# Message sums carried through PSUM and a node stage in one pass, in a two-layer graph network

**Profiler page.** How to read it: one execution, slowest core, us unless ns; L and a number is a source line. 1 busy time by engine, 2 the same in 40 slices (tenths; PEclk the granted TensorE clock), 3 DMA queues, 4 the chain that set the end, 5 groups by cost and what they waited for, 6 DMA issues and landing times. The chain is left out here.

```text
span 1373.0 us, 29774 instructions
## 1 busy us (share of the span) xinstructions
PE 1069.8 (78%) x8076; PEld 955.3 (70%) x8076; DVE 1088.3 (79%) x2198; ACT 818.5 (60%) x2284; POOL 911.3 (66%) x898
## 2 busy tenths in 40 slices
PE   6576798698788688669978888888788888878760
PEld 4365697588678687557667777777678777777740
DVE  8887788888887566656468888888988898898866
ACT  4260497389379658504567666666666666666416
POOL 0677777777777777730276777777777777777304
PEclk9695699999989999899989999999998999999875
DMA  2111333334333444411223333333333333333001
GB/s 69 37 49 51 108 109 111 111 96 120 108 97 112 118 133 134 132 36 46 62 69 103 101 100 99 97 99 99 100 96 97 98 97 98 100 102 90 24 1 47
DMA packets 154724, 122.11 MB, mean 89 GB/s; under 512 B 19931, under 2 KB 139960, under 8 KB 154568
## 3 DMA queue, kind: packets, MB, share of 16 engines
q1 hardware_dynamic: 126888, 63.47, 16.2%
q0 software_dynamic: 27680, 56.74, 15.0%
HBM read 116.90 MB, written 3.24 MB: 88 GB/s over the span
## 5 line engine op out<-in xcount | busy, mean ns | idle before, releaser
L488 POOL DMA_INDIRECT gathered<-in_x,row_idx x416 | 431.0, 1036 | 156.7 <-issue 124.4
L1435 POOL DMA_INDIRECT xl<-xl_rows,src_idx x429 | 438.5, 1022 | 142.2 <-issue 128.3
L1713 PE MATMUL ps_cs<-w_e,attr_t 128*125 128x128 f32 x904 | 184.8, 288 | 0.0
L1714 PE MATMUL ps_cs<-src_sum,onehot_ct 128*125 x904 | 184.3, 288 | 0.0
L499 ACT ACTIVATE apart<-column,dst_lo 125x128 f32<-125x128 f32 x452 | 143.9, 389 | 21.7 <-DVE dst_lo L860 14.7
L1015 PE MATMUL ps_g<-gathered,onehot_s 128*128 x1040 | 154.6, 296 | 0.0
L1448 ACT ACTIVATE apart<-column,dst_lo 125x128 f32<-125x128 f32 x452 | 144.2, 395 | 5.4 <-PEq L1140 5.3
L1713 PEld LDWEIGHTS ps_cs<-w_e,attr_t 128*125 128x125 f32 x904 | 146.4, 203 | 0.0
L1714 PEld LDWEIGHTS ps_cs<-src_sum,onehot_ct 128*125 128x125 f32 x904 | 145.8, 203 | 0.0
L1015 PEld LDWEIGHTS ps_g<-gathered,onehot_s 128*128 128x128 f32 x1040 | 141.5, 210 | 5.0 <-issue 0.2
L738 DVE TENSOR_TENSOR src_sum<-src_sum,ps_g 128x516 f32 x130 | 89.5, 688 | 66.7 <-PE ps_g L1015 56.6
(11 more groups left out here) (325 smaller groups left out, 2286.8 us busy)
## 6 DMA issues: line engine op xcount, KB each, us to landing
attr<-in_ea SPq DMA_DIRECT2D x452, 62.5 KB
attr_c<-in_ea SPq DMA_DIRECT2D x452, 62.5 KB
xl<-xl_rows,src_idx POOLq DMA_INDIRECT x449, 3.2
gathered<-in_x,row_idx POOLq DMA_INDIRECT x416, 3.4
xl_rows<-x_nodes SPq DMA_DIRECT2D x5, 320.0 KB, 2.5
out<-x SPq DMA_DIRECT2D x4, 320.0 KB
out<-x SPq DMA_DIRECT2D x1, 256.0 KB
gathered<-in_src SPq DMA_DIRECT2D x1, 207.5 KB
```

The lines of the kernel that those rows point to most:

```text
L488: pool.indirect_dma_start(out=rows[:, k % (RING_G * U), 0:P], out_offset=None, in_=a["x"], in_offset=bass.IndirectOffsetOnAxis(ap=row_idx[ ...
L1435: pool.indirect_dma_start(out=xl[off % RING][:, u, :], out_offset=None, in_=m.xl_rows, in_offset=bass.IndirectOffsetOnAxis(ap=m.src_idx[:, ...
L1713: pe.matmul(out, attr_t[off % 2][:, u, :], m.w_e[:], start=True, stop=False)
L1714: mm = pe.matmul(out, onehot_t[off % 2][:, u, :], m.src_sum[:, bass.ds(numbers_of["node", off][u], 1), 0:P], start=False, stop=True)
```

**Timings so far.**

| what | value |
|---|---|
| median of three runs | 1379.99 us |
| the profiled execution's own time, and its span | 1374.87 us, 1373.0 us |
| busy: TensorE / VectorE / ScalarE / GpSimd | 1069.8 / 1088.3 / 818.5 / 911.3 us |
| share of the span | 78% / 79% / 60% / 66% |
| first instruction of the node stage | 615.9 us |
| ScalarE's copy of 128x500 from PSUM (L1459) | 575 ns |
| gathers of the edge stage (L1435): busy, mean of one | 438.5 us, 1022 ns |

**Reference program.**

```python
# layer 0 (x[src] averaged at dst, then a dense layer)
agg = segment_sum(x[src], dst) / (deg[:, None] + 1e-6)
x = layernorm(x + relu(concatenate([x, agg], axis=1) @ W + b))
# layer 1 (attention over the edges and one loop per node, 4 heads of 32)
loop_attr = segment_sum(edge_attr, dst) / maximum(cnt, 1.0)[:, None]
x_l = x @ W_l + b_l
x_r = x @ W_r + b_r
s = leaky_relu(x_l[src_f] + x_r[dst_f] + concatenate([edge_attr, loop_attr]) @ W_e, 0.2)
alpha = softmax over the edges of one target of sum(s * att) per head
out = segment_sum(x_l[src_f] * alpha, dst_f) + bias
x = layernorm(x + out)
```

**Patch.** In the edge stage the sums of a window are no longer added by VectorE: TensorE copies the four node tiles' sums from SBUF into PSUM with the identity in float32, adds the new rows on top of them, and ScalarE copies the result back. The node stage goes over the nodes in one pass: the product with W_l is taken from the rows before they are normalized, with the column means taken out of W_l and W_r, and mean and scale are applied when the product is stored; a second loop makes the products with W_r and W_e. The half of the dense layer that needs only x is computed in the last steps of the first stage. In the loops of the node stage only the new lines are shown; the old ones stand in the kernel above.

```diff
+def carry_window(pe, m, ps, sums, base, width):
+
+
+    for half in range(U // 2):
+        pe.matmul(ps[:, 2 * half:2 * half + 2, 0:width], m.ident[:], sums[:, 2 * half:, :][:, bass.ds(base, 2), :],
+                  start=True, stop=False, skip_group_check=True)
...
+            put("half", [(k,) for k in spread(self.NT + 1, 79, 101, j)], 0.85)
...
+                    elif task == "half":
+                        n = which[0]
+                        act.wait_ge(half_turned, n + 1)
+                        if n < NT:
+                            mm = act.copy(x_t[:], ps_t[:, 0:P])
+                        if n:
+                            mm = act.copy(m.x1[:, n - 1, :], ps_t[:, P:2 * P])
+                        mm.then_inc(half_copied, 1)
...
+            def half_product(n):
+
+                if n == 0:
+                    pe.wait_ge(split_done, 1)
+                    pe.wait_ge(loc_ready, NP)
+                else:
+                    pe.wait_ge(half_copied, n)
+                    pe.matmul(ps_t[:, P:2 * P], x_t[:], m.w0[:, 0, :], start=True, stop=False)
+                    mm = pe.matmul(ps_t[:, P:2 * P], m.ones3[:], m.bias3[:, 0:P], start=False, stop=True)
+                if n < NT:
+                    mm = pe.transpose(ps_t[:, 0:P], m.x[:, n, :], m.ident[:])
+                mm.then_inc(half_turned, 1)
...
+            def add_half(n):
+                dve.wait_ge(product, n + 1)
+                dve.scalar_tensor_tensor(m.x1[:, n, :], ps_p[n % 2][:, 0:D], degree[:, 0, side(n)], m.x1[:, n, :],
+                                         ALU.mult, ALU.add).then_inc(added, 1)
...
+            def end_chunk(c):
+                y = m.x1[:, chunk(c), :]
+                dve.wait_ge(added, (c + 1) * CH)
+                link(dve.scalar_tensor_tensor(y, y, 0.0, m.x[:, chunk(c), :], ALU.max, ALU.add))
+                y_ready[c] = step.n
+                link(dve.tensor_reduce(minus_mean[:, chunk(c)], y, AX.X, ALU.add))
+                centered[c] = step.inc(dve.tensor_scalar(minus_mean[:, chunk(c)], minus_mean[:, chunk(c)], -1.0 / D, None,
+                                                         ALU.mult))
...
+            def store_left(n):
+                dve.wait_ge(left_product, n + 1)
+                dve.scalar_tensor_tensor(m.x[:, n, :], ps_x[n % 2][:, 0:D], rstd[:, side(n)], b_lr[:, 0, :],
+                                         ALU.mult, ALU.add).then_inc(left_stored, 1)
...
+            for i in range(NT + LX + 1):
+                if i < NT:
+                    add_half(i)
+                if i == 1:
+                    dve.wait_ge(rows_ready, 1)
+                    step.inc(dve.tensor_copy(m.att[:], ps_row[:, 0:D]))
+                    step.inc(dve.tensor_copy(m.bias[:], ps_row[:, D:2 * D]))
+                    step.inc(dve.tensor_copy(b_lr[:], ps_row[:, 2 * D:4 * D].rearrange("p (s d) -> p s d", s=2)))
+                if i == 2:
+                    dve.wait_ge(rows_ready, 2)
+                    link(dve.tensor_tensor(w_c[:], m.w_lr[:], ps_x[1][:, 0:2 * D].rearrange("p (s d) -> p s d", s=2),
+                                           ALU.subtract))
+                    weights_ready[0] = step.n
+                if i % CH == CH - 1 and i < NT:
+                    end_chunk(i // CH)
+                if (i - 10) % CH == 0 and 0 <= (i - 10) // CH < NCH:
+                    find_variance((i - 10) // CH)
+                if (i - LX) % CH == 0 and 0 <= (i - LX) // CH < NCH:
+                    find_scale((i - LX) // CH)
+                if 0 <= i - LX < NT:
+                    store_left(i - LX)
+            for n in range(NT):
+                dve.wait_ge(product, NT + n + 1)
+                dve.scalar_tensor_tensor(m.src_sum[:, n, 0:D], ps_p[n % 2][:, 0:D], rstd[:, side(n)], b_lr[:, 1, :],
+                                         ALU.mult, ALU.add).then_inc(added, 1)
+            dve.wait_ge(added, 2 * NT)
+            dve.wait_ge(left_stored, NT)
             for c in range(NCH):
                 s = square[:, chunk(c), :]
-                dve.wait_ge(stored, NT + (c + 1) * CH)
+                dve.wait_ge(squared, NT + (c + 1) * CH)
                 link(dve.tensor_tensor(s, s, m.x[:, chunk(c), :], ALU.add))
                 link(dve.tensor_tensor(s, s, m.src_sum[:, chunk(c), 0:D], ALU.add))
                 link(dve.scalar_tensor_tensor(s, s, SLOPE, s, ALU.mult, ALU.max))
                 link(dve.tensor_tensor(s, s, repeat(m.att[:], 1, CH), ALU.mult))
                 step.inc(dve.tensor_reduce(m.loop_score[:, chunk(c), :], s.rearrange("p n (h c) -> p n h c", h=g.H),
                                            AX.X, ALU.add))
+                dve.wait_ge(sqrt_done, NCH + (c + 1) * CH)
+                step.inc(dve.tensor_tensor(m.x1[:, chunk(c), :], m.x1[:, chunk(c), :], repeat(m.bias[:], 1, CH), ALU.add))
...
+            def square_up(n):
+                if n % CH == 0:
+                    act.wait_ge(steps_sem, centered[n // CH])
+                if n:
+                    act.wait_ge(squared, n)
+                act.activation(deviation[:], m.x1[:, n, :], ACT.Square, bias=minus_mean[:, side(n)],
+                               accum_out=var[:, side(n)]).then_inc(squared, 1)
...
+            for k in range(NT + LB):
+                if k < NT:
+                    act.wait_ge(turned, NT + k + 1)
                     if k >= 4:
+                        act.wait_ge(left_product, NT + k - 3)
+                    act.copy(edge_t[k % 4][:], ps_t[k % 2][:, 0:P]).then_inc(copied, 1)
+                n = k - LB
+                if n >= 0:
+                    if n == 0:
+                        act.wait_ge(steps_sem, degree_ready[0])
+                    act.wait_ge(left_product, NT + n + 1)
+                    act.activation(square[:, n, :], ps_x[n % 2][:, 0:D], ACT.Identity,
+                                   scale=degree[:, 1, side(n)]).then_inc(squared, 1)
+            act.wait_ge(steps_sem, scale_ready[NCH - 1])
+            for n in range(NT):
+                act.activation(m.x1[:, n, :], m.x1[:, n, :], ACT.Identity, bias=shift[:, side(n)],
+                               scale=rstd[:, side(n)]).then_inc(sqrt_done, 1)
...
+            def turn_mean(n):
+                if n >= 2:
+                    pe.wait_ge(copied, n - 1)
+                pe.transpose(ps_t[n % 2][:, 0:P], m.src_sum[:, n, 0:D], m.ident[:]).then_inc(turned, 1)
+
+            def multiply_mean(n):
+                pe.wait_ge(copied, n + 1)
+                if n >= 2:
+                    pe.wait_ge(added, n - 1)
+                pe.matmul(ps_p[n % 2][:, 0:D], mean_t[n % 4][:], m.w0[:, 1, :], start=True, stop=True).then_inc(product, 1)
+
+            def turn_y(n):
+                pe.wait_ge(steps_sem, y_ready[n // CH])
+                if n:
+                    pe.wait_ge(y_copied, n)
+                pe.transpose(ps_y[:, 0:P], m.x1[:, n, :], m.ident[:]).then_inc(y_turned, 1)
+
+            def multiply_y(n):
+                pe.wait_ge(y_copied, n + 1)
+                if n == 0:
+                    pe.wait_ge(steps_sem, weights_ready[0])
+                if n >= 2:
+                    pe.wait_ge(left_stored, n - 1)
+                pe.matmul(ps_x[n % 2][:, 0:D], y_t[:, n, :], w_c[:, 0, :], start=True, stop=True).then_inc(left_product, 1)
+
+            for k in range(NT + LX):
+                if k < NT:
+                    turn_mean(k)
+                if k == 0:
+                    pe.matmul(ps_row[:, 0:2 * D], m.ones_row[:], m.rows[0:1, :, :].rearrange("p c d -> p (c d)"),
+                              start=True, stop=True)
+                    pe.matmul(ps_row[:, 2 * D:4 * D], m.ones3[:], m.bias3[:, D:3 * D], start=True, stop=True).then_inc(
+                        rows_ready, 1)
+                    pe.wait_ge(steps_sem, 1)
+                    pe.matmul(ps_x[1][:, 0:2 * D], average[:], m.w_lr[:].rearrange("p s d -> p (s d)"), start=True,
+                              stop=True).then_inc(rows_ready, 1)
+                if 1 <= k <= NT:
+                    multiply_mean(k - 1)
+                if 0 <= k - LY < NT:
+                    turn_y(k - LY)
+                elif k < LY:
+                    pe.matmul(ps_x[0][:], m.zeros[:, 0:P], m.zeros[:], start=True, stop=True)
+                else:
+                    pe.wait_ge(added, NT)
+                    pe.matmul(ps_p[0][:], m.zeros[:, 0:P], m.zeros[:], start=True, stop=True)
+                if k >= LX:
+                    multiply_y(k - LX)
+            for k in range(NT + LB):
+                if k < NT:
+                    if k >= 2:
+                        pe.wait_ge(copied, NT + k - 1)
+                    pe.transpose(ps_t[k % 2][:, 0:P], m.attr_sum[:, k, 0:D], m.ident[:]).then_inc(turned, 1)
+                    if k >= 2:
+                        pe.wait_ge(added, NT + k - 1)
+                    pe.matmul(ps_p[k % 2][:, 0:D], y_t[:, k, :], w_c[:, 1, :], start=True, stop=True).then_inc(
+                        product, 1)
```

(144 more changed lines are left out.)

78 lines of the change are left out of this document (14 added, 64 removed).

**After the run.** The edit cost 2.0% of the run time.

The changed kernel took 1407.59 us, the median of four runs (1406.17 to 1413.1), against 1378.05 us in the same comparison: a ratio of 1.0199, 95% interval 1.0164 to 1.0234. The span of the profiled execution is 1411.3 us, against 1373.0 us before. That is +38.3 us in this pair of traces, where the medians differ by 29.5.

A forecast was written before the change was run, and what follows sets the result against it. It took GpSimd's gathers as the edge stage's pace, with TensorE paying for the change: 1380 + 17 (edge stage) - 6 (node stage) = 1391 us. It predicted 1390 us, range 1366 to 1411; faster 0.31, within 0.5% 0.22, slower 0.47.

The forecast's parts named there:

- The gathers set the pace before: Edge stage: GpSimd's gathers, 5.3 us a step of four, set the pace, so VectorE's saved 0.71 us buys little.
- The carry costs TensorE 0.7 us a step: Edge stage, TensorE: two float32 matmuls of 272 columns, about 0.95 us, replace two bf16 clears: 0.7 us a step more.
- I guess 0.1 us for the additional table loads: Edge stage, TensorE: the added table loads were guessed to cost 0.1 us a step.
- TensorE's idle time by issue: Edge stage: TensorE's idle time from issue at L1675, 24.7 us, was expected to stay.
- a step 0.15 us longer: Edge stage: net lengthening expected per step, over 113 steps about +17 us.
- 0.34 of wait: Edge stage: TensorE's wait for VectorE at L134, 0.34 us a step, which it can give back.
- Some of the 5% that its clock lacked: Edge stage: TensorE can regain some of its missing clock, up to 0.2 us a step.
- The way to the other side: TensorE gets full clock, stays under 5.3 us a step, only the shorter node stage counts: 1371 us; faster 0.31.
- ScalarE's further copy fits in its idle time: Edge stage: ScalarE's added copy, some 0.62 us, fits in its idle time.
- The node stage gains 6 us: Node stage: the new form takes 89 us against about 95 us, so -6 us.
- the half product in the first stage costs nothing: First stage: the products moved there run beside gathers that set its pace, so nothing was counted.
- 37 rounds of 1.1 us, 27 of 0.8 us and 25 us: Node stage, new form: these rounds plus a VectorE loop no longer overlapped, some 25 us, put at 89 us.

**Why the prediction was right about the direction and wrong about the size.**

It was right that the edge stage gets slower because TensorE becomes its bound, and wrong by more than half of the loss: the 1390 us forecast are 12 us above the 1378.05 us of before, and 29.5 us were measured. The main cause of the measured outcome is a small load that the change puts into TensorE's queue: every third step it reads the places of the next windows from a table into registers. With everything of the change kept but that load (the sums carried in from a fixed place), the kernel took 1364.38 us, 0.9871 (0.9826 to 0.9916) of the time before; with the load, 1407.59 us; with the load twice, 1438.39 us.

**The gathers set the pace before: right.** A gather took 1.02 us and 0.30 us of issue, four of them 5.3 us, which was the step. With the bf16 clear in place of the carry and three gathers a step in place of four the kernel took 1334.4 us, against 1360.0 us with four. So taking 0.71 us a step off VectorE shortened no step. It may have counted behind the last gather: there the stage ran 50.4 us more before, and 33.9 and 37.3 us in the two kernels (the bf16 clear in place of the carry, and the carry from a fixed place) that had all four gathers, no addition on VectorE and no third load. What of this is the addition's was not isolated.

**The carry costs TensorE 0.7 us a step: right.** A step with nothing else in it went from 3.76 to 4.45 us, before to after. On its own this cost fits beside the gathers: with the carry and no third load six steps took 31.3 us of TensorE, and 31.8 us were the pace before. But it uses up TensorE's room, so that what comes on top counts in full.

**"I guess 0.1 us for the additional table loads": this is the step that failed.** The row was there: TensorE's idle time by issue, 24.7 us over 55 steps, which the prediction left standing as a constant, was the two table loads that before already had every third step, of 0.85 us each in the trace. In the longest stall of a group of six steps TensorE stood still 1.59 us with two loads (before, and with the carry from a fixed place), 2.42 us with three and 3.49 us with four. The load that the change adds takes 0.78 us for three numbers; the two others take 0.85 us for twelve. Per group of six steps, from the kernel with the fixed place to the kernel after: that stall +0.83 us, a second one three steps later +0.74 us (a step of 4.57 us became 5.31), and 1.1 us from the clock. That is 2.7 us in six steps, 31.3 to 34.0 us, or 0.45 us a step where 0.1 was guessed: 0.26 us of stall and 0.18 us of clock. The Trainium skill, "DMA: Bandwidth & Descriptors", in "Latency and other measured facts", gives `tensor_load` a floor of about 600 ns. The traces do not show that floor: one number took VectorE 0.31 us, two took TensorE 0.55 us, and four from a place that is a multiple of four 0.33 us.

**The sum, "a step 0.15 us longer": does not follow from its terms.** The carry's 0.7 and the loads' 0.1, less 0.34 of wait and 0.2 of clock, leave 0.26 us, so 29 us over 113 steps and 1403 us in all; 0.15 is about what is left without the loads. The right sum would have come near the measured time by luck, since the loads cost 0.45 us and the rest came to nothing: without the third load six steps were 0.5 us shorter than before.

**"Some of the 5% that its clock lacked": right without the third load, wrong with it.** The granted clock stayed at 0.95 in the middle of the stage, before and after. In the step behind a stall of 2.42 us it was 0.76 over the step, which then took 7.12 us; behind one of 1.59 us, with the carry before it, 1.00 and 6.01 us. Of the last 17 groups of the stage the clock fell in that step in 13 before, in 1 with the carry from a fixed place, and in all 17 in the kernel after. So TensorE, busier with the carry, did regain its clock, and lost it again where it stood still longer. The Trainium skill, "TensorE: Matmul & The Clock Gate", Part 1, says that the clock depends on how busy the engine has lately been; these steps agree, but the length of the stall alone does not decide it: before, the step behind a stall of 1.59 us and a wait of 0.69 us ahead of it mostly had 0.76 too, and with the load twice some steps behind 3.49 us kept 1.00 and took 5.46 us.

**The way to the other side, 1371 us (1380 less 6 is 1374), named the condition:** TensorE gets its full clock and stays under the gathers' 5.3 us a step. That is what happened without the load, at 1364.38 us. It was the right rival, and a load of three numbers stood between it and the outcome.

**ScalarE's further copy fits in its idle time: mostly.** Cut to 8 of 136 columns it gave back 12.5 us of the whole (1395.06 us). In its trace the clock did not fall in four groups in which it fell after (some 1.65 us each); how the shorter copy brings that about, and the rest, stays open.

**The node stage gains 6 us, and the half product in the first stage costs nothing: right in the sum, not in the parts.** With the edge stage of before the kernel took 1373.85 us, 0.9946 (0.9918 to 0.9973), about 5 us less. From its first instruction to the first of the edge stage the node stage took 90.2 us before, 83.8 us after and 80.1 to 82.7 us in six variants of the kernel after, so it gained 6 to 10 us. From the last gather of the first stage to the node stage it took 19.0 us before and 20.6 to 23.3 us with the half product, so 2 to 4 us of that went back. The working did not give the 6 us either: 37 rounds of 1.1 us, 27 of 0.8 us and 25 us are 87 us, and 77 units of 1.15 us are 89 us.

What stays open: the third load without the carry was not run, so whether it alone would have exceeded the gathers' pace is not known. TensorE had 30.2 us of its own in six steps without either, and 31.8 us of room. Why the clock falls behind one stall and not behind another was not isolated.

**What to carry to other kernels.**

An engine's sequence holds more than its matmuls. Before moving work onto an engine that is close to the pace of the stage, add up its busy time, its idle time by issue and its waits; if they are nearly the whole stretch, each further register load counts in full. Its price can be read before the change: from the issue rows the engine already has, and from the loads themselves, which stand under the line that loads the numbers and not among the busy groups. Where an address has to come from a table, the prices here (twelve numbers in 0.85 us, three in 0.78) speak for fetching the numbers of many steps in one load, which no run here tried. And try the change with a constant address first: that tells the price of the work from the price of finding its place.

**What the runs showed of the hardware that had not been expected.**

Loads of table numbers into TensorE's registers ran one behind the other, and matmuls waited for them: the longest stalls were 1.59, 2.42 and 3.49 us at two, three and four loads. What one load took depended on how many numbers it fetched and on where they begin. Two, three and four numbers took 0.55, 0.78 and 1.01 us, some 0.23 us for each further one, but four from a place of the table that is a multiple of four took 0.33 us, and eight and twelve from such places 0.59 and 0.85 us. By these prices, as an estimate, a load of four numbers at such places every fourth step would have cost less than half of the load of three every third step; that was not run. A matmul whose operand's place comes from a register took no longer than one with a fixed place: plain steps were 4.45 and 4.48 us in both kernels. And a stall can come with more than its length: the 0.83 us of the third load came with 1.1 us in the step behind it, in which the granted clock was 0.76 and not 1.00.
